# A scan tile's partitions renumbered from state-major to channel-major, with its row loads reshaped to match

### Which function is being tuned?

```python
B, L, DM, ED, N, R, K = (2, 256, 256, 512, 16, 64, 4)   # x itself is (8, 1024, 256)
delta = softplus(dt @ dt_proj_w.T + dt_proj_b)           # (b, t, 512)
A = -jnp.exp(A_log)                                      # (512, 16)
dA = jnp.exp(delta[..., None] * A)                       # (b, t, 512, 16)
BX = delta[..., None] * Bm[:, :, None, :] * xc[..., None]
# hs[t] = dA[t] * hs[t-1] + BX[t], along t
_, hs = jax.lax.associative_scan(comb, (dA, BX), axis=1)
y = jnp.einsum('blen,bln->ble', hs, Cm) + D * xc
```

### What was edited?

A tile's partition p held state p // 32 and channel p % 32; now it holds channel p // 4 and state p % 4. Four row loads, the 64 small loads of `A_log` and the matrix `sum_n` follow. A load of delta or u, which wrote 4 copies of a block of 32 rows, now writes each of 32 rows 4 times in a row; a load of B or C, which wrote each of 4 rows 32 times, now writes the block of 4 rows 32 times. The bytes, the number of loads, and all instructions of the compute engines in shape and number stay as they were.

```diff
@@ sp_scan: load_delta, load_u
-                    "(o e) t -> o e t", o=1).broadcast_to([NQ, EL, G])).then_inc(d_landed[c].sem, 16)
+                    "(e o) t -> e o t", o=1).broadcast_to([EL, NQ, G])).then_inc(d_landed[c].sem, 16)
...
-                    "(o e) t -> o e t", o=1).broadcast_to([NQ, EL, G])).then_inc(u_landed[c].sem, 16)
+                    "(e o) t -> e o t", o=1).broadcast_to([EL, NQ, G])).then_inc(u_landed[c].sem, 16)
@@ sp_scan: load_b, load_c
-                    "n (o t) -> n o t", o=1).broadcast_to([NQ, EL, G])).then_inc(b_landed[b % 2].sem, 16)
+                    "(o n) t -> o n t", o=1).broadcast_to([EL, NQ, G])).then_inc(b_landed[b % 2].sem, 16)
...
-                    "n (o t) -> n o t", o=1).broadcast_to([NQ, EL, G])).then_inc(c_landed[b % 2].sem, 16)
+                    "(o n) t -> o n t", o=1).broadcast_to([EL, NQ, G])).then_inc(c_landed[b % 2].sem, 16)
@@ block.sync
-            for n in range(NS):
-                q, at = divmod(n, NQ)
-                for m in range(KE):
-                    e.dma_start(a_rep[EL * at:EL * at + EL, 16 * m + 4 * q:16 * m + 4 * q + 4],
-                                d["A_log"][m * P:(m + 1) * P, n:n + 1].rearrange("(c e) o -> e (c o)", e=EL),
-                                allow_slow_non_contiguous=True).then_inc(s_a, 16)
+            for k in range(TILES):
+                row, n = k // 16 * P + EL * (k % 4), k // 4 % 4 * NQ
+                e.dma_start(a_rep[:, k:k + 1], d["A_log"][row:row + EL, n:n + NQ],
+                            allow_slow_non_contiguous=True).then_inc(s_a, 16)
@@ block.vector
-            e.tensor_reduce(sum_n[:, :], ident[:, :].rearrange("p (n e) -> p e n", e=EL), AX.X, ALU.add).then_inc(s_diag, 1)
+            e.tensor_reduce(sum_n[:, :], ident[:, :].rearrange("p (e n) -> p e n", n=NQ), AX.X, ALU.add).then_inc(s_diag, 1)
```

More of the change, by code:

```diff
@@ L971, in act_scan @@
                 if step == 0 and i == 0:
-                    e.wait_ge(s_a, 16 * NS * KE)
+                    e.wait_ge(s_a, 16 * TILES)
                     e.activation(a_rep[:, :], a_rep[:, :], ACT.Exp).then_inc(s_act, 1)
```

### What did one profiled run look like?

How to read it: one execution, slowest core, us unless ns; L and a number is a source line. 1 busy time by engine, 2 the same in 40 slices (tenths; PEclk the granted TensorE clock), 3 DMA queues, 4 the chain that set the end, 5 groups by cost and what they waited for, 6 DMA issues and landing times.

```text
span 3955.6 us, 54603 instructions
## 1 busy us (share of the span) xinstructions
PE 3084.5 (78%) x17328; PEld 1920.6 (49%) x17328; DVE 2618.3 (66%) x5644; ACT 2396.2 (61%) x5299; POOL 2646.7 (67%) x1590
## 2 busy tenths in 40 slices
PE   6878787897968879786987978798797969856347
PEld 4545353454636546453654546364454636533126
DVE  3347867685767857586676857578575967757551
ACT  5566767575756667575675757567575756644221
POOL 1127878776867777686776768677776867755550
PEclk9888888898989989898998989899898889878678
DMA  2022424233343433334343343434333343433321
GB/s 67 12 89 93 144 97 143 100 136 137 123 156 112 156 115 124 136 120 155 117 152 108 128 136 122 155 116 152 117 121 137 119 157 117 147 124 129 118 104 34
DMA packets 273678, 477.26 MB, mean 121 GB/s; under 512 B 26162, under 2 KB 81074, under 8 KB 273394
## 3 DMA queue, kind: packets, MB, share of 16 engines
q1 hardware_dynamic: 273394, 473.78, 34.0%
HBM read 388.79 MB, written 84.93 MB: 120 GB/s over the span
## 4 chain that ended last, share of the span: by engine, by line
PE 38%; DMA 19%; POOL 10%; DVE 10%; SPq 8%; issue 7%; ACT 7%; DVEq 0%; ACTq 0%; POOLq 0%
PE bank L482 11%; DMA d_rows<-delta_dram 8%; DMA u_rows<-u_dram 8%; PE bank L490 6%; POOL h_rows L1503 6%; PE bank L605 5%; SPq L1626 4%; PE bank L741 3%; PE bank L727 3%; POOL h_rows L1513 3%; PE bank L680 3%; DVE h_rows L1279 3%; PE bank L515 3%; PE bank L527 2%; DMA c_rows<-bc_dram 2%
## 5 line engine op out<-in xcount | busy, mean ns | idle before, releaser
L1503 POOL TENSOR_TENSOR h_rows<-u_rows,b_rows 128x1024 f32<-128x1024 f32 x512 | 1200.2, 2357 | 544.8 <-DMA u_rows<-u_dram 367.7
L1513 POOL TENSOR_TENSOR h_rows<-h_rows,c_rows 128x1024 f32<-128x1024 f32 x480 | 1129.4, 2359 | 248.0 <-DVE state L1286 156.1
L967 ACT ACTIVATE bank<-d_rows,a_rep 128x512 f32<-128x512 f32 x1024 | 694.3, 687 | 535.7 <-DMA d_rows<-delta_dram 372.5
L1279 DVE TENSOR_TENSOR_SCAN h_rows<-bank,state,h_rows 128x512 f32<-128x512 f32 x480 | 602.4, 1272 | 280.5 <-ACT bank L967 206.6
L1279 DVE TENSOR_TENSOR_SCAN h_rows<-bank,h_rows 128x512 f32<-128x512 f32 x480 | 576.6, 1212 | 238.2 <-ACT bank L967 165.5
L796 ACT ACTIVATE prob<-prob,neg_max 128x256 f32<-128x256 f32 x1024 | 509.4, 504 | 22.2 <-DVE neg_max L1062 22.1
L527 PE MATMUL bank<-ident,prob 128*128 128x128 f32 x2048 | 342.9, 295 | 167.6 <-ACT prob L796 113.9
L527 PEld LDWEIGHTS bank<-ident,prob 128*128 128x128 f32 x2048 | 245.1, 149 | 383.4 <-issue 298.0
L680 PE MATMUL bank<-h_rows,sum_n 128*32 128x512 f32 x2048 | 319.2, 700 | 121.1 <-POOL h_rows L1513 101.9
L1062 DVE CUSTOM_DVE_ANT_0 prob<-bank,bands 128x256 f32<-128x256 f32 x896 | 334.8, 417 | 112.5 <-PE bank L515 76.4
L515 PE MATMUL bank<-kT,q_own 32*128 32x256 f32 x2048 | 309.6, 423 | 13.2 <-DVE h_rows L1279 4.8
(11 more groups left out here) (164 smaller groups left out, 5256.2 us busy)
## 6 DMA issues: line engine op xcount, KB each, us to landing
u_rows<-u_dram SPq DMA_DIRECT2D x256, 256.0 KB
d_rows<-delta_dram SPq DMA_DIRECT2D x256, 256.0 KB
b_rows<-bc_dram SPq DMA_DIRECT2D x256, 256.0 KB
c_rows<-bc_dram SPq DMA_DIRECT2D x256, 256.0 KB
w<-in_W SPq DMA_DIRECT2D x28, 1024.0 KB, 7.9
zs_dram<-region_b SPq DMA_DIRECT2D x64, 256.0 KB, 8.0
xc_dram<-region_b SPq DMA_DIRECT2D x64, 256.0 KB, 7.5
u_dram<-region_b SPq DMA_DIRECT2D x64, 256.0 KB, 2.4
```

The lines of the kernel that those rows point to most:

```text
L967: e.activation(banks[at.bank][:, :], d_rows[:, c, :], ACT.Exp, scale=a_rep[:, k:k + 1]).then_inc(filled[at.bank], 1)
L1279: e.tensor_tensor_scan(rows, banks[at.bank][:, :], rows, start, ALU.mult, ALU.add).then_inc(drained[at.bank], 1)
L1503: e.tensor_tensor(half_of(i, b, half), u_rows[:, 2 * half:2 * half + 2, :], twice(b_rows[:, b % 2, :]), ALU.mult).then_inc(bx_ready.sem, 1)
L1513: e.tensor_tensor(rows, rows, twice(c_rows[:, b % 2, :]), ALU.mult).then_inc(hc_ready.sem, 1)
```

### What were the times without the change?

| | before |
|---|---|
| median of 3 runs | 3952.65 us (3944.54 to 3953.09) |
| the profiled execution | 3957.49 us |
| span of the profile | 3955.6 us |
| TensorE busy | 3084.5 us (78%) |
| GpSimd busy | 2646.7 us (67%) |
| VectorE busy | 2618.3 us (66%) |
| ScalarE busy | 2396.2 us (61%) |
| granted TensorE clock, mean | 0.869 of full |
| DMA moved | 477.26 MB, 121 GB/s |

### What happened to the run time?

New time over old: 0.8908, so faster.

| | before | after |
|---|---|---|
| median | 3952.87 us (3944.54 to 3958.18, 4 runs) | 3520.14 us (3515.51 to 3526.14, 4 runs) |
| ratio | | 0.8908, 95% interval 0.8886 to 0.893 |
| span of the profile | 3955.6 us | 3515.4 us |
| TensorE busy / idle | 3084.5 / 871.1 us | 2997.9 / 517.5 us |
| granted TensorE clock, mean | 0.869 | 0.919 |

Idle is the span less the busy time. The kernel is 432.7 us faster (3952.87 - 3520.14). The page after, with the lines that answer to the earlier trace rows: busy times, the chain's shares, the row loads with their median from issue to landing, and the load that landed in 4.2 us before.

What follows compares the result with a forecast made beforehand. No engine was taken as full; slow row loads held the chain, with GpSimd's 544 us of load waits as the bound. About 325 us of it returns: 3953 - 325 = 3628 us; no range given, the other side 3,975 us.

Steps and rivals of the forecast that it cites:

- Four outer entries mean 4 of 16 engines, 32 mean 16: Row loads: 4 outer entries spread a load over 4 of 16 DMA engines; 32 were expected to use 16.
- 256 KB per 2.44 us is the pace of the queue, and SyncE is held at it: Queue of row loads: drains 256 KB per 2.44 us (107 GB/s), and SyncE's issues are held at that pace.
- Landings fall from 13.6 to about 4 us, issues to 0.5: Row loads: landings of about 4 us instead of 13.6, issues near 0.5 us where one took 2.44.
- GpSimd's 544 us and ScalarE's 372 us of waits go: Waits removed: GpSimd's for u and B, 367.7 + 176.6 = 544 us; in parallel ScalarE's for delta, 372.5 us.
- 60% of the 544 us comes back, about 325 us: Kernel time: some 60% of GpSimd's removed waits gained, about 325 us; the rest becomes TensorE and stage-order waits.
- TensorE, at 3084.5 us busy, would be at 85%: TensorE: busy time stays 3084.5 us, so its share of the span rises from 78% to 85%.
- The other side: sixteen engines on the same few DRAM rows collide, and landings stay long: Row loads: reads of the same DRAM rows set duration; landings stay 13.6 us, kernel 3,975 us; thought unlikely.

### Why was the prediction right, and which of its terms was too small?

The main cause of the outcome, 432.7 us less, is the number of DMA engines that one row load was spread over: 4 before, 16 after. It is set by the outermost dimension of the load's pattern. The change made it 32 by renumbering the partitions; the runs between keep the old numbering, one issue for each load and the same bytes, and differ in that dimension and in which rows are read. The share is that of the busy DMA engines in a full queue: 0.26 is 4 of 16, 0.53 is 8, and 1 or slightly more is all.

| outer entries | full queue moves | DMA engines' share | kernel |
|---|---|---|---|
| 4 (the kernel before) | 102 GB/s | 0.26 | 3952.87 us |
| 4 (old numbering, other rows read for delta and u) | 102 GB/s | 0.26 | 3952.75 us |
| 8 (old numbering, other rows read) | 204 GB/s | 0.53 | 3627.32 us |
| 16 (old numbering, other rows read) | 275 GB/s | 1.04 | 3528.73 us |
| 32 (the change) | 386 GB/s | 1.06 | 3520.14 us |

Point by point, by what the prediction said:

- **"Four outer entries mean 4 of 16 engines, 32 mean 16."** Right. Two readings that do not rest on each other show it: the share of busy DMA engines in a full queue, 0.26 against 1.06, and the count of small packets. The 1,024 row loads added 12,288 packets under 512 B, 12 each (16 less 4), while the bytes rose by only 0.05 MB (477.26 to 477.31), about 4 bytes a packet; with 8 outer entries it was 4 packets for each load (8 less 4). The Trainium skill, "DMA: Bandwidth & Descriptors", in the section on why a DMA increments its semaphore by 16, states that each engine that takes part ends with a write that counts up the semaphore, and that the number of engines is the largest up to 16 that divides both slowest dimensions. The packets and shares agree with both statements for 4, 8, 16 and 32 outer entries.
- **"256 KB per 2.44 us is the pace of the queue, and SyncE is held at it."** Right. In a burst SyncE issued a load each 2.4 to 2.5 us before, each 1.1 to 1.2 us with 8 outer entries, and mostly each 0.6 us after. An issue that meets no backlog took 0.50 to 0.60 us in all three. The forecast's remark that the pace is the same for loads that repeat rows 4 and 32 times holds as well: in a burst before, an issue of B took 2.39 us beside 2.33 to 2.44 us for u and delta.
- **"Landings fall from 13.6 to about 4 us, issues to 0.5."** Right: medians of 3.9 us for u and 3.1 us for delta, B and C, and 0.52 to 0.60 us. In the worst bursts 7.1 us still stands on the chain.
- **"GpSimd's 544 us and ScalarE's 372 us of waits go."** Right: 8.3 us and 17.6 us remain, and cutting seven eighths of the bytes of the row loads on top, in all groups but the first, brings 3514.43 us, no measurable gain over 3520.14. Their bytes held nothing more.
- **"60% of the 544 us comes back, about 325 us."** This is the mis-sized term, a guess without a row behind it; 433 us came back, 80%. GpSimd's idle time fell from 1308.9 us (3955.6 - 2646.7) to 869.0 us (3515.4 - 2646.4), by 440 us. Of the 536 us of load waits that went, only about 96 us (536 - 440) came again as other waits. Those that grew most are for VectorE: 156.1 to 207.0 us and 86.1 to 119.3 us at the product with C, and 167.8 to 203.6 us in attention. The forecast had let 219 us come again, as waits on TensorE and on the order of the stages. GpSimd's waits for TensorE hardly grew (6.4 to 9.4 us in all); it was ScalarE that came to wait more for TensorE, 675.5 instead of 578.2 us.
- **"TensorE, at 3084.5 us busy, would be at 85%."** The share was right by luck, since busy time and span both came out lower than forecast. TensorE's idle time fell by 354 us (871.1 to 517.5), nearly all of it in waits for ScalarE (673.0 to 325.4 us), and its busy time fell too, by 87 us (3084.5 to 2997.9), for the same 17,328 matmuls. The two make up the 440 us of the spans. The 87 us go with the granted clock, 0.869 before and 0.919 after. The rows show how: in a burst of the kernel before, a load of u landed after 13.60 us, GpSimd waited for it with a small layer-norm step behind it, and TensorE did nothing for 17.66 us. Its clock went to 0.50, the lower of the two levels (1.2 of 2.4 GHz), work resumed there, and the next 8 us had 0.70 in the mean. In the eight kernels of this case busy time and clock went together: 3084.5 us at 0.869 (before), 3083.6 and 3082.1 at 0.870, 3026.5 at 0.905, 3024.6 at 0.907, 3008.6 at 0.916, 2997.9 at 0.919 (after), 2992.0 at 0.922. A busy time of 2997.9 us at the forecast share of 85% would have given 3527 us instead of 3629. That the clock is the cause of the 87 us was read from the rows and not tried by itself.
- **"The other side: sixteen engines on the same few DRAM rows collide, and landings stay long."** It did not happen. Loads of B and C, 16 engines on 4 rows, land in 3.1 us like those of delta, which read 32. Nor did the repeated reading matter at 4 outer entries: the kernel before with each load of delta and u reading 128 different rows took 3952.75 us, ratio 0.9999.

The gain does not need the new numbering of partitions either: with the old one, one issue for each load and 16 outer entries the kernel took 3528.73 us, and with each load cut into four of 32 outer entries 3623.83 us, in spite of four times the issues.

Two things stay open. The 9 us between 16 outer entries with the old numbering (3528.73 us) and the change (3520.14 us) go with a landing of u of 4.7 against 3.9 us and, in a burst, with 275 against 386 GB/s at full engines. The DMA engines were busy 44.1% of that run's span, and 40.9% after the change. The two differ in the rows that they read and in the order, and which of these counts was not tried. As a difference in time the 9 us are small: the intervals of the two ratios overlap (0.8913 to 0.8944 and 0.8886 to 0.893). And with each load cut into four loads of 4 outer entries the kernel took 3985.59 us. It is slow by the engines, by SyncE's longer issues of 0.607 us, or by both; in its burst the queue moved 101 GB/s at a share of 0.26, and four issues take about as long as four engines need for the same bytes, so that run does not tell.

### What carries over to other kernels?

Look at the outermost dimension of a DMA's pattern, above all where a stride-0 repeat is written first: with 4 entries it cut the rate of a full queue to a quarter. The signs in a profile are a DMA busy share that stays flat at 0.26 with a flat 102 GB/s while engines wait for landings, and DMA issues of 2.44 us where others of the same kind take 0.5; an average over the span (34%, 121 GB/s) hides it. When the layout is free, number partitions so that a dimension of 16 or 32, the two sizes that used all the engines here, comes outermost, and count also what the busiest compute engine gains from shorter pauses, since here its busy time fell by 87 us with its idle time.

### What did the runs show of the hardware beyond this?

- A load of 64 KB cost SyncE 0.421 us an issue when it had one plain dimension of 32 rows, and 0.607 us (both medians) when the same 32 rows were given as 4 by 8, never under 0.598 us. A load of 128 rows took 0.50 us at the least with 4 outer entries, 0.57 with 8 and 0.51 with 16 or 32. The form of the pattern, and not only the bytes, has a part in the cost of an issue.
- Other transfers that share the queue gained too. The stores to `zs_dram`, not touched by the change, landed after 2.0 us in the median where they had taken 8.0 us, and those to `xc_dram` after 2.6 instead of 7.5 us.
- The DMA engines' mean busy share rose from 34.0% to 40.9% for the same bytes, which is more than the shorter span alone would make of it (38.3%): 0.340 x 3955.6 = 1345 us of all engines before, 0.409 x 3515.4 = 1438 us after, 7% more engine time for the same rows. At full spread the same bytes keep the engines busy somewhat longer, and it did not matter here.
